# First attention's contexts times output weights: three f16 products instead of one fp32, in a four-sequence audio tower on Trainium2

**Profile.** How to read it: one execution, slowest core, us unless ns; L and a number is a source line. 1 busy time by engine, 2 the same in 40 slices (tenths; PEclk the granted TensorE clock), 3 DMA queues, 4 the chain that set the end, 5 groups by cost and what they waited for, 6 DMA issues and landing times.

```text
span 262.6 us, 5573 instructions; the slowest of 8 cores (261.8 to 262.6 us)
## 1 busy us (share of the span) xinstructions
PE 248.8 (95%) x1924; PEld 120.3 (46%) x1924; DVE 215.2 (82%) x559; ACT 158.4 (60%) x233; POOL 135.1 (51%) x258
## 2 busy tenths in 40 slices
...
GB/s 119 254 107 128 113 3 11 52 63 62 1 64 0 2 63 61 61 62 2 1 66 57 5 120 2 2 0 4 2 0 3 1 2 15 5 4 22 0 15 25
DMA packets 12040, 10.37 MB, mean 40 GB/s; under 512 B 4398, under 2 KB 11246, under 8 KB 11886
## 3 DMA queue, kind: packets, MB, share of 16 engines
...
HBM read 3.12 MB, written 0.52 MB: 14 GB/s over the span
## 4 chain that ended last, share of the span: by engine, by line
PE 65%; DVE 21%; POOL 6%; issue 6%; ACT 1%; DVEq 0%; POOLq 0%
PE c_bank L1680 19%; PE g_bank L1487 17%; PE s_bank L1664 11%; PE m_bank L1487 8%; DVE shift L1269 3%; PE s_bank L1512 2%; PE c_bank L1512 1%; DVE part_sum L1297 1%; DVE ln_stats L1199 1%; DVE xn L1230 1%; DVE hid_lo L1311 1%; DVE ln_parts L1234 1%; POOL o_tmp L833 1%; DVE shift_wide L1269 1%; PE g_bank L1758 1%
## 5 line engine op out<-in xcount | busy, mean ns | idle before, releaser
L957 ACT ACTIVATE probs<-s_bank,exp_scale 128x1024 f32<-128x1024 f32 x64 | 71.4, 1116 | 37.9 <-PE s_bank L1664 32.1
L1269 DVE TENSOR_REDUCE shift<-m_bank 128x2 f16<-128x1020 f32 x60 | 73.3, 1221 | 17.8 <-PE m_bank L1487 16.9
L1680 PE MATMUL c_bank<-probs,xn 128*64 128x512 f32 (+1 forms) x256 | 64.8, 609 | 0.0
L824 POOL TENSOR_TENSOR z_all<-z_whole,z_all 128x512 f16<-128x512 f32 x16 | 18.5, 1172 | 35.2 <-ACT z_whole L922 35.2
L806 POOL TENSOR_TENSOR ln_r<-ln_var,minus_half 128x4 f32<-128x4 f32 x16 | 17.2, 1078 | 30.6 <-DVE ln_var L1204 30.4
L1680 PEld LDWEIGHTS c_bank<-probs,xn 128*64 128x64 f32 (+1 forms) x256 | 14.6, 135 | 27.9 <-issue 25.6
L1664 PE MATMUL s_bank<-q_both,k_twice 64*128 64x512 f16 x128 | 24.8, 384 | 0.6 <-ACT probs L957 0.6
L1664 PE MATMUL s_bank<-q_shift,k_one 64*128 64x512 f16 x128 | 24.3, 376 | 0.0
L1487 PE MATMUL m_bank<-k_twice,q_both 64*128 64x510 f16 x112 | 21.6, 381 | 1.1 <-DVE shift L1269 0.8
L830 POOL TENSOR_TENSOR y_tmp<-y_tmp 128x256 f32<-128x256 f32 x14 | 10.1, 724 | 21.3 <-DVE y_tmp L1344 21.2
L830 POOL TENSOR_TENSOR vo_tmp<-vo_tmp 128x256 f32<-128x256 f32 x14 | 10.2, 727 | 15.8 <-DVE vo_tmp L1289 15.8
...
## 6 DMA issues: line engine op xcount, KB each, us to landing
q_both<-z_all SPq DMA_DIRECT2D x16, 128.0 KB, 2.4
k_twice<-z_all SPq DMA_DIRECT2D x15, 128.0 KB, 2.4
...
```

What stands on the lines that cost most here:

```text
L824: g.tensor_tensor(z_all[:, k, 1, :], z_whole[k % 2][:], z_all[:, k, 0, :], ALU.subtract).then_inc(heads_lo_in.sem, 1)
L957: a.activation(probs[m % PROBS][:], s_pair[:], ACT.Exp, scale=exp_scale[:, of:of + 1]).then_inc(probs_ready.sem, 1)
L1269: v.tensor_reduce(to, max_banks(b, m)[:, :, 0:T], axis=AX, op=ALU.max, negate=True).then_inc(max_ready.sem, 1)
L1680: last = t_.matmul(c_bank[s * D:(s + 1) * D, :], xn1[b % 2][0:keys, j, :], probs[q % PROBS][0:keys, s, :], start=j == 0, stop=j == NB - 1, ...
```

**Starting point.**

| what | value |
|---|---|
| median of 3 runs | 264.91 us (264.80 to 264.96) |
| the profiled execution | 264.37 us, span 262.6 us on its slowest core |
| spans of the eight cores | 261.8 to 262.6 us |
| granted TensorE clock | 0.997 to 1.0 on every core |
| busy in the span: TensorE matmuls (PE) | 248.8 us (95%) |
| VectorE (DVE) | 215.2 us (82%) |
| ScalarE (ACT) | 158.4 us (60%) |
| GpSimd (POOL) | 135.1 us (51%) |
| chain of waits that ended last | PE 65%, DVE 21%, POOL 6%, issue 6%, ACT 1% |

**Task.**

```python
q = jnp.einsum('btd,hrd->bhtr', x, Q)
k = jnp.einsum('bud,hrd->bhur', x, K)
attn = jax.nn.softmax(jnp.einsum('bhtr,bhur->bhtu', q, k) / sqrt(d), axis=-1)
ctx = jnp.einsum('bhtu,bud->bhtd', attn, x)
out = jnp.einsum('bhtd,hde->bte', ctx, VO)     # this product
```

**Patch.** The fp32 product becomes three f16 products: high part times high weights, high times low, low times high. ScalarE copies the contexts out in fp32 with a factor of 1/128 (two buffers of one pair each, in place of two of four pairs), then casts this copy to f16 (`context_high`), and GpSimd subtracts the high part from the copy (`context_low`). The weights are scaled by a power of two found from their largest value and split by GpSimd once; VectorE's inverse of the sums takes a second instruction that undoes the scale. The step tables of all five engines are laid anew; the excerpt shows the end of TensorE's. Over the whole table the `warm` products go from 262 to 226, of which those of sequence 2, in the stretch after the last attention, from 43 to 10.

```diff
 PE_STEPS = """
...
-lg@1.3 ctx@3.8 scores@3.12 hid@2.0 ctx@3.9 ctx@3.10 ctx@3.11 scores@3.13 av@1.0 ctx@3.12 gate@2.0 y@2.0 scores@3.14
-y@2.1 scores@3.15 ctx@3.13 ctx@3.14 ctx@3.15 y@2.2 vo@3.0 sums@3.0 vo@3.1 e1@0.0 y@2.3 vo@3.2 vo@3.3 e1@0.1 xt4@1.0
-e1@0.2 rh@1.0 e2@0.0 e1@1.0 rl@1.0 e2@0.2 xt3@2.0 o@0.0 xt2@3.0 o@0.1 e1@1.1 hid@3.0 warm@2.20 o@0.2 o@0.3 zl@2.0
-warm@2.7 vl@2.0 gate@3.0 y@3.0 y@3.1 y@3.2 y@3.3 e1@1.2 lg@2.0 lg@2.1 lg@2.2 e2@1.0 e2@1.2 warm@2.4 lg@2.3 warm@2.12
...
+lg@1.3 hid@2.0 scores@3.12 ctx@3.8 ctx@3.9 ctx@3.10 ctx@3.11 av@1.0 gate@2.0 scores@3.13 y@2.0 scores@3.14 y@2.1
+scores@3.15 ctx@3.12 ctx@3.13 ctx@3.14 ctx@3.15 y@2.2 y@2.3 sums@3.0 vo@3.0 vo@3.1 e1@0.0 e1@0.1 vo@3.2 e1@0.2 xt4@1.0
+vo@3.3 warm@2.5 rh@1.0 e1@1.0 e2@0.0 e2@0.2 rl@1.0 o@0.0 xt3@2.0 o@0.1 xt2@3.0 hid@3.0 e1@1.1 o@0.2 zl@2.0 vl@2.0
+o@0.3 e1@1.2 gate@3.0 y@3.0 lg@2.0 y@3.1 y@3.2 y@3.3 lg@2.1 e2@1.0 lg@2.2 e2@1.2 lg@2.3 o@1.0 o@1.1 av@2.0 xt3@3.0
...
-        context = [sb(f"context{i}", [P, PAIRS, 512]) for i in range(2)]
+        context = [sb(f"context{i}", [P, 512]) for i in range(2)]
-        vo_blocks = sb("vo_blocks", [P, PAIRS, 2, D])
+        context_parts = [[sb(f"context_{n}{i}", [P, PAIRS, 512], F16) for n in ("hi", "lo")] for i in range(2)]
+        vo_blocks = [sb(f"vo_blocks_{n}", [P, PAIRS, 2, D], F16) for n in ("hi", "lo")]
...
-            def vo_first_off(b, k):
+            def split_values(b, k):
 
+                pool.wait_ge(scales_made.sem, scales_made.at(0))
                 pool.wait_ge(weights_in, 16 * 5)
                 link(g.tensor_tensor(vo_w, vo_w, vo_first, ALU.subtract))
+                link(g.tensor_scalar(vo_w, vo_w, rsigma[:, SG_VO:SG_VO + 1], WS, ALU.mult, ALU.mult))
                 pool.wait_ge(vo_spread, 1)
+                high, low = vo_blocks
                 for s in range(2):
                     half = slice(s * D, (s + 1) * D)
-                    last = g.tensor_scalar(vo_blocks[half, :, s, :], vo_w[half], 1.0 / XS, None, ALU.mult)
+                    last = g.tensor_copy(high[half, :, s, :], vo_w[half])
                 link(last)
+                for s in range(2):
+                    half = slice(s * D, (s + 1) * D)
+                    last = g.tensor_tensor(low[half, :, s, :], vo_w[half], high[half, :, s, :], ALU.subtract)
+                last.then_inc(values_split, 1)
+                pool.wait_ge(values_split, 1)
+
+            def context_low(b, k):
+
+                pool.wait_ge(contexts_high.sem, contexts_high.at(b, k))
+                if b >= 2:
+
+                    pool.wait_ge(attended.sem, attended.at(b - 2, NB - 1))
+                g.tensor_tensor(context_parts[b % 2][1][:, k, :], context[k % 2][:], context_parts[b % 2][0][:, k, :],
+                                ALU.subtract).then_inc(contexts_split.sem, 1)
...
             def context_out(b, p):
 
                 act.wait_ge(contexts_ready.sem, contexts_ready.at(b, NB * p + NB - 1))
+                before = contexts_in.back(b, p, 2)
+                if before:
+
+                    act.wait_ge(contexts_split.sem, contexts_split.at(*before))
+                    moved = sums_moved[before[0] % 2][p % 2]
+                    act.wait_ge(moved.sem, moved.at(before[0] // 2, before[1] // 2))
+                a.activation(context[p % 2][:], c_bank[:], ACT.Copy, scale=CS).then_inc(contexts_in.sem, 1)
+
+            def context_high(b, p):
+
+                act.wait_ge(contexts_in.sem, contexts_in.at(b, p))
                 if b >= 2:
 
                     act.wait_ge(attended.sem, attended.at(b - 2, NB - 1))
-                    act.wait_ge(sums_turned.sem, sums_turned.at(b - 2))
-                a.activation(context[b % 2][:, p, :], c_bank[:], ACT.Copy).then_inc(contexts_in.sem, 1)
+                a.activation(context_parts[b % 2][0][:, p, :], context[p % 2][:], ACT.Copy).then_inc(contexts_high.sem, 1)
...
             def invert_sums(b, k):
                 dve.wait_ge(sums_turned.sem, sums_turned.at(b))
-                v.reciprocal(inv_sums[b % 2][:].rearrange("p h n -> p (h n)"),
-                             bank("sums", b)[:, 0:H0 * NB]).then_inc(sums_inverted.sem, 1)
+                inverse = inv_sums[b % 2][:].rearrange("p h n -> p (h n)")
+                ve_sums.link(dve, v.reciprocal(inverse, bank("sums", b)[:, 0:H0 * NB]))
+                v.tensor_scalar(inverse, inverse, unscale[:, SG_VO:SG_VO + 1], None, ALU.mult).then_inc(sums_inverted.sem, 1)
...
-                    pe.wait_ge(contexts_in.sem, contexts_in.at(b, PAIRS - 1))
+                    pe.wait_ge(contexts_split.sem, contexts_split.at(b, PAIRS - 1))
                 bank_free("vo", b, k)
                 for p in range(PAIRS):
                     last = product(bank("vo", b, k)[:, columns(p)],
-                                   [(context[b % 2][:, p, columns(k)], vo_blocks[:, p].rearrange("p s d -> p (s d)"))])
+                                   [(context_parts[b % 2][h][:, p, columns(k)], vo_blocks[w][:, p].rearrange("p s d -> p (s d)"))
+                                    for h, w in ((0, 0), (0, 1), (1, 0))])
                 last.then_inc(attended.sem, 1)
```

More of the change, by code:

```diff
@@ L65 @@
 HS = 4096.0
+CS = 1.0 / 128.0
 LN_EPS, BN_EPS = 1e-5, 1e-3
@@ L72 @@
 SEGMENTS = [(W_HID, W_Z), (W_Z, W_V), (W_V, W_R), (W_R, W_E), (W_E, W_ALL)]
-SG_HID, SG_Z, SG_V, SG_R, SG_E, SG_MIX, SG_B1 = range(H0, H0 + 7)
-N_SG = H0 + 7
+SG_HID, SG_Z, SG_V, SG_R, SG_E, SG_MIX, SG_B1, SG_VO = range(H0, H0 + 8)
+N_SG = H0 + 8
 R_D, R_3, R_G, R_L = 0, E0 * D, E0 * D + E1 * D, E0 * D + E1 * D + NB * E0
@@ L105 @@
[L105 to L119, removed]
@@ L125 @@
[L125 to L129 removed]
+warm@0.27 xq@0.0 warm@0.7 conv@0.0 spread_bn@0.0 turn_heads@0.0 warm@0.18 xq@1.0 turn_head_peaks@0.0 warm@0.17
@@ new lines @@
+spread_heads@0.0 conv@1.0 warm@0.26 xt1@0.0 warm@0.23 z@0.0 warm@0.10 z@0.1 z@0.2 z@0.3 max@0.0 max@0.1 warm@1.19
+max@0.2 warm@1.15 max@0.3 warm@1.5 turn_wo@0.0 warm@1.5 max@0.4 warm@1.13 shift@0.0 warm@1.15 max@0.5 warm@1.3
+scores@0.0 warm@1.13 max@0.6 fold_model@0.0 scores@0.1 ctx@0.0 max@0.7 scores@0.2 xt1@1.0 scores@0.3 shift@0.1 max@0.8
+ctx@0.1 ctx@0.2 z@1.0 turn_weight_peaks@0.0 max@0.9 scores@0.4 z@1.1 spread_weights@0.0 max@0.10 ctx@0.3 scores@0.5
+max@0.11 ctx@0.4 z@1.2 scores@0.6 ctx@0.5 max@0.12 shift@0.2 z@1.3 scores@0.7 max@0.13 ctx@0.6 scores@0.8 max@0.14
@@ new lines @@
+ctx@0.7 scores@0.9 max@0.15 ctx@0.8 scores@0.10 max@1.0 shift@0.3 xq@2.0 ctx@0.9 max@1.1 scores@0.11 ctx@0.10 max@1.2
+scores@0.12 ctx@0.11 max@1.3 scores@0.13 ctx@0.12 shift@1.0 max@1.4 scores@0.14 ctx@0.13 max@1.5 scores@0.15 ctx@0.14
+max@1.6 scores@1.0 ctx@0.15 max@1.7 scores@1.1 ctx@1.0 max@1.8 scores@1.2 shift@1.1 sums@0.0 vo@0.0 max@1.9 scores@1.3
+vo@0.1 vo@0.2 max@1.10 scores@1.4 ctx@1.1 max@1.11 scores@1.5 vo@0.3 ctx@1.2 scores@1.6 max@1.12 ctx@1.3 shift@1.2
+conv@2.0 scores@1.7 ctx@1.4 ctx@1.5 scores@1.8 ctx@1.6 ctx@1.7 xt2@0.0 scores@1.9 max@1.13 hid@0.0 ctx@1.8 scores@1.10
@@ new lines @@
+max@1.14 xt1@2.0 xq@3.0 ctx@1.9 z@2.0 z@2.1 gate@0.0 z@2.2 max@1.15 y@0.0 y@0.1 z@2.3 y@0.2 shift@1.3 scores@1.11
+max@2.0 y@0.3 max@2.1 scores@1.12 ctx@1.10 ctx@1.11 max@2.2 scores@1.13 ctx@1.12 max@2.3 scores@1.14 ctx@1.13
+shift@2.0 scores@1.15 max@2.4 ctx@1.14 ctx@1.15 max@2.5 scores@2.0 max@2.6 scores@2.1 ctx@2.0 sums@1.0 vo@1.0 max@2.7
+vo@1.1 xt3@0.0 vo@1.2 max@2.8 scores@2.2 ctx@2.1 max@2.9 shift@2.1 zl@0.0 vo@1.3 scores@2.3 max@2.10 vl@0.0 lg@0.0
+conv@3.0 scores@2.4 max@2.11 ctx@2.2 scores@2.5 ctx@2.3 shift@2.2 max@2.12 scores@2.6 ctx@2.4 ctx@2.5 scores@2.7
@@ new lines @@
+max@2.13 lg@0.1 lg@0.2 xt1@3.0 scores@2.8 ctx@2.6 z@3.0 z@3.1 lg@0.3 scores@2.9 max@2.14 ctx@2.7 xt2@1.0 scores@2.10
+max@2.15 av@0.0 hid@1.0 scores@2.11 ctx@2.8 ctx@2.9 shift@2.3 z@3.2 z@3.3 max@3.0 ctx@2.10 gate@1.0 max@3.1 ctx@2.11
+scores@2.12 max@3.2 y@1.0 y@1.1 max@3.3 scores@2.13 ctx@2.12 max@3.4 scores@2.14 y@1.2 xt4@0.0 shift@3.0 scores@2.15
+max@3.5 ctx@2.13 ctx@2.14 max@3.6 scores@3.0 ctx@2.15 max@3.7 scores@3.1 y@1.3 rh@0.0 max@3.8 scores@3.2 shift@3.1
+sums@2.0 rl@0.0 max@3.9 scores@3.3 ctx@3.0 ctx@3.1 max@3.10 scores@3.4 vo@2.0 vo@2.1 max@3.11 scores@3.5 ctx@3.2
@@ L134 @@
[L134 to L148, removed]
@@ L149 @@
-vl@3.0 lg@3.0 o@1.2 lg@3.1 o@1.3 lg@3.2 rl@2.0 lg@3.3 route@2.0 av@3.0 moments4@3.0 centre4@3.0 route_end@2.0
-parts4@3.0 o@2.0 o@2.1 o@2.2 rl@3.0 o@2.3 route@3.0 route_end@3.0 o@3.0 o@3.1 o_last@3.0
+signs@0.0 kernel_signs@0.0 bn_pair@0.0 heads_first@0.0 clear@0.0 heads_peak@0.0 conv@0.0 moments1@0.0 heads_tops@0.0
+centre1@0.0 parts1@0.0 heads_split@0.0 heads_split@0.1 conv@1.0 moments1@1.0 max@0.0 max@0.1 max@0.2 max@0.3 max@0.4
+wo_turned@0.0 shift_row@0.0 max@0.5 centre1@1.0 max@0.6 parts1@1.0 max@0.7 weight_peaks@0.0 max@0.8 weight_tops@0.0
@@ new lines @@
+max@0.9 max@0.10 weight_scales@0.0 max@0.11 max@0.12 max@0.13 max@0.14 max@0.15 max@1.0 max@1.1 max@1.2 max@1.3
```

(57 more changed lines are left out.)

44 lines of the change are left out of this document (25 added, 19 removed).

**Forecast.** TensorE was taken to bound the kernel during attention. The sum was 264.9 - 4.4 - 0.5 + 0.8 + 0.8 = 261.6 us, with a range of 258.0 to 265.3 us.

**Effect.** The kernel needs nearly the same time, 0.47% more.

The changed kernel takes 266.07 us (266.02 to 266.34, 4 runs) against 264.86 us for the kernel before: a ratio of 1.0047, with a 95% interval from 1.0031 to 1.0063. It is slower by 0.5%, outside the forecast range of 258.0 to 265.3 us.

What follows compares the result with a forecast made beforehand.

Steps and rivals of the forecast that it cites:

- Its gain of the product, 4.9 us: Output product: twelve steps of the first three sequences save 4.4 us, the last four at the turn about 0.5 us.
- TensorE bounds the attention, so what leaves it leaves the time.: Attention, 120 to 150 us: TensorE busy 29.86 of 30 us; time removed there leaves the total if other engines keep up.
- A product step falls from 1.09 to 0.72 us, 5.9 us in 16 steps.: Each `vo` step: eight fp32 instructions, 1.09 us, become twelve f16 products, about 0.72 us; 0.37 us less per step.
- Casts, subtractions and the longer way to the product cost 1.6 us.: Last context to its product: 0.8 us; VectorE's load, later roots behind GpSimd and longer weight setup: perhaps another 0.8 us.
- The other side: the attention held by VectorE, turn and opening losing 2.5 us, 266 us.: VectorE limits attention, hardly 1.5 of 4.4 us arrive; turn and opening lose 2.5 us: about 266 us; slower 0.15.

**Why the prediction was wrong.**

The main cause of the measured outcome is the new layout of the step tables, in two parts. With the old fp32 product, the new order and 82 more filler products (the `warm` products, whose results nobody reads), the kernel took 267.56 us at full clock, 2.5 us more than the kernel before. And the changed kernel's fillers, 226 in place of 262, let TensorE's clock fall to half around 210 to 217 us, and on two cores a second time between 12 and 20 us; with the 82 more it took 264.23 in place of 266.07 us. Against these 2.5 and 1.8 us stands the f16 product's gain, 3.3 us: from the fp32 product in the new order to the f16 product in it, 267.56 to 264.23 us, both with the 82 fillers. The sum is +1.1 us, and +1.2 us was measured; as these are differences along one row of kernels they have to add up, and that they do is no further proof.

The forecast of 261.6 us was 4.5 us too low. One term of its sum was mis-sized, and two costs were put at nothing: the order of the steps by itself, and the fillers. Its gain of the product, 4.9 us, was 1.6 us too large; its 1.6 us for the casts, the subtractions and all else that came with the product was 0.9 us less than the order cost; and 1.8 us of clock were not in it.

- *TensorE bounds the attention, so what leaves it leaves the time.* Right for the most part. Seven more products in each step, 6.2 us in all, made the kernel 5.7 us longer, and of the 3.9 us by which the f16 product shortens its steps the kernel became 3.3 us shorter.
- *A product step falls from 1.09 to 0.72 us, 5.9 us in 16 steps.* Mis-sized. In the same order, from the neighbour ahead of a step to the one behind it, f16 saves 3.9 us in 16 steps, 0.24 us a step. From the start of a step to the start of what follows, the f16 step takes 0.72 us in the mean, as forecast; the fp32 step takes 0.98 us (1.00 us in the kernel before). The 1.09 us was a long instance. The Trainium skill, "TensorE: Matmul & The Clock Gate", section "Back-to-back issue gap", puts the start-to-start time of an isolated product at full clock at N / 2.4 + 2.5 ns, 55.8 ns for 128 columns, and that of a stream of weight loads and products at about 81 ns. The trace agrees with the first and not with the second: each of these products has its own weight load, and they start 56 ns apart, 12 products in 0.67 us in the shortest step.
- *Casts, subtractions and the longer way to the product cost 1.6 us.* The wrong cost. With casts and subtractions cut to 8 of 512 columns in the last two of four sequences the time did not fall (264.63 against 264.23 us). What costs is the order, which the forecast did not price: 2.2 us more from the first to the last context product and 1.0 us more from there to the last scaling by the sums, with the fp32 product. Of the 2.2 us, 1.7 are seen as waits of TensorE for VectorE's maxima, 2.5 us in place of 0.8; about 0.4 us come of one VectorE instruction that took 1.06 in place of 0.17 us in that run and not in the f16 kernels, so the order's price for the f16 kernel is nearer 2.1 us (an estimate), and the product's gain nearer 2.9 us. What of this gain's 3.9 us did not arrive is missing in the first sequence (0.5 us) and at the turn (0.6 us); whether whole casts cost the 0.5 us is open.
- *The fillers.* The change takes the fillers behind the last attention from 43 to 10, and the kernel before had TensorE already short of work there, busy for 8.45 of 10 us from 200 us on. I gave it no price. This step alone decided the sign: with 82 fillers more the kernel is faster, 0.9977 (0.9968 to 0.9987). The Trainium skill, on the same page, section "What's actually happening", says that TensorE's clock is gated between half and full by how busy it has lately been. In direction the traces agree: from 205 to 215 us TensorE is busy for 7.44 us in the changed kernel on a core that kept its clock, and five of the eight cores fell there; it is 9.14 us in the kernel before and 9.59 us with the 82 fillers, and no core fell.
- *The other side: the attention held by VectorE, turn and opening losing 2.5 us, 266 us.* The time was met, and by luck, since the mechanism was right only in part. In the changed kernel on core 3 opening and turn lost 0.3 and 0.7 us, not 2.5, and the clock, which is not in that account, took 1.8 us. VectorE's load is a small part: half the positions in its maxima gave 1.4 us in the new kernel and 1.5 us in the old, and inside the attention 1.9 and 1.1 us.

What stays open: whether an order exists that has the f16 product's longer way covered and does not lose the 2.5 us. With the f16 product put into the old order, with the subtractions placed by hand, the kernel took 290.09 us; TensorE waited 13.0 us for them on core 3, and the clock was 0.964 to 0.982. So the product did not fit into the old order in that way, but not shown is that it needed this one. Which of the two groups of fillers, opening or turn, brought how much of the 1.8 us was not measured either.
